# Cross attention in an fp32-accurate transformer layer: query sums made during the projections, loads reordered, output banks rescaled in place

**Profile.** The page is one execution under the profiler, slowest core; times in us unless marked ns, Lnnn a source line. Parts: engine busy times, 40 slices in busy tenths (PEclk is TensorE's granted clock), DMA queues, the critical chain, the costliest instruction groups (busy, mean ns, idle before and its releaser), DMA issues.

```text
span 1391.3 us, 17591 instructions
## 1 busy us (share of the span) xinstructions
PE 1342.9 (97%) x6228; PEld 1092.6 (79%) x6228; DVE 929.5 (67%) x1412; ACT 716.4 (51%) x1165; POOL 208.2 (15%) x252
## 2 busy tenths in 40 slices
PE   7999889999999999999999988999999999999999
PEld 6878767878878888787788876877777888888887
DVE  6666757567666657757567646686766676777665
ACT  3332435556665656745566652554533435666561
POOL 3003500000000000000000000344422013112023
PEclk9999999999999999999999998999999999999999
DMA  7466355474656657466474452900510456988766
GB/s 248 153 213 230 128 187 181 143 238 137 220 170 204 205 151 258 124 221 198 130 251 137 145 178 72 277 8 31 213 36 31 152 191 210 322 303 296 265 241 214
DMA packets 103032, 254.30 MB, mean 183 GB/s; under 512 B 10097, under 2 KB 56241, under 8 KB 89457
## 3 DMA queue, kind: packets, MB, share of 16 engines
q1 hardware_dynamic: 89280, 194.02, 43.0%
q0 software_dynamic: 10784, 48.93, 10.0%
q10 hardware_dynamic: 2880, 10.22, 1.9%
HBM read 210.67 MB, written 41.42 MB: 181 GB/s over the span
## 4 chain that ended last, share of the span: by engine, by line
PE 79%; DVE 9%; DMA 6%; issue 2%; SPq 2%; ACT 2%; POOL 1%; DVEq 0%; POOLq 0%; ACTq 0%
PE banks L37 21%; PE banks L39 20%; PE banks L38 20%; DMA b_p_in<-pt_dram 6%; PE a_banks L37 3%; PE a_banks L38 3%; PE a_banks L39 3%; PE banks L1184 2%; DVE b_k_lo L1604 2%; PE banks L1155 2%; PE banks L1168 1%; DVE V_lo L1609 1%; SPq L753 1%; DVE b_turned L1661 1%; DVE b_PT_lo L1620 1%
## 5 line engine op out<-in xcount | busy, mean ns | idle before, releaser
L37 PE MATMUL banks<-V_hi,b_PT_hi 128*128 128x512 f32 x512 | 204.1, 399 | 13.6 <-DVE b_PT_lo L1620 13.4
L38 PE MATMUL banks<-V_lo,b_PT_hi 128*128 128x512 f32 x512 | 201.3, 393 | 0.0
L39 PE MATMUL banks<-V_hi,b_PT_lo 128*128 128x512 f32 x512 | 201.1, 393 | 0.0
L37 PEld LDWEIGHTS banks<-V_hi,b_PT_hi 128*128 128x128 f32 x512 | 97.3, 190 | 41.4 <-DVE b_PT_lo L1620 21.7
L1339 ACT ACTIVATE b_PT_hi<-b_p_in 128x512 fp32r<-128x512 f32 x64 | 40.0, 625 | 168.9 <-DMA b_p_in<-pt_dram 168.9
L1620 DVE TENSOR_TENSOR b_PT_lo<-b_p_in,b_PT_hi 128x512 fp32r<-128x512 f32 x64 | 44.1, 689 | 119.5 <-ACT b_PT_hi L1339 119.5
L2712 DVE TENSOR_TENSOR e_lo<-e_raw,e_hi 128x1024 fp32r<-128x1024 f32 x80 | 96.2, 1242 | 33.2 <-ACT e_hi L2539 32.7
L39 PEld LDWEIGHTS banks<-V_hi,b_PT_lo 128*128 128x128 f32 x512 | 97.3, 190 | 20.7
L38 PEld LDWEIGHTS banks<-V_lo,b_PT_hi 128*128 128x128 f32 x512 | 97.5, 191 | 19.8
L839 POOL DMA_DIRECT2D b_s<-mask x32 | 23.2, 725 | 579.0 <-DVE b_turned L1661 576.0
L37 PE MATMUL banks<-b_k_hi,QT_hi 128*128 128x512 f32 x256 | 100.6, 393 | 5.3 <-DVE b_k_lo L1604 5.3
(11 more groups left out here) (359 smaller groups left out, 3269.8 us busy)
## 6 DMA issues: line engine op xcount, KB each, us to landing
b_v_raw<-kv SPq DMA_DIRECT2D x30, 1024.0 KB, 6.0
e_raw<-w_up SPq DMA_DIRECT2D x40, 512.0 KB, 5.0
e_raw<-w_down SPq DMA_DIRECT2D x40, 512.0 KB, 6.3
b_k_raw<-kv SPq DMA_DIRECT2D x19, 1024.0 KB, 5.3
raw<-kv SPq DMA_DIRECT2D x18, 1024.0 KB, 5.4
b_s<-mask POOLq DMA_DIRECT2D x32, 512.0 KB, 7.0
pt_dram<-b_turned SPq DMA_DIRECT2D x64, 256.0 KB, 2.6
b_p_in<-pt_dram SPq DMA_DIRECT2D x256, 64.0 KB, 4.7
```

What stands on the lines that cost most here:

```text
L37: pe.matmul(out, lhs_hi, rhs_hi, start=first, stop=False, skip_group_check=onto)
L38: pe.matmul(out, lhs_hi, rhs_lo, start=False, stop=False, skip_group_check=onto)
L39: return pe.matmul(out, lhs_lo, rhs_hi, start=False, stop=last, skip_group_check=onto)
```

**Old kernel.**

| | before |
|---|---|
| time, median of 3 | 1391.89 us |
| the profiled execution: its own time / its span | 1393.09 / 1391.3 us |
| PE busy | 1342.9 us (97%) |
| DVE busy | 929.5 us (67%) |
| ACT busy | 716.4 us (51%) |
| POOL busy | 208.2 us (15%) |
| copies of output banks to SBUF (ACT, L1350) | 64 x 1014 ns, 64.9 us |
| low parts of keys (DVE, L1604) | 62 x 1221 ns, 74.0 us |

**Computes.**

```python
x = x + _L0_xattn_ref(_layernorm(x, axis=-1), mask, ctx_2048, ctx_2048, Wq, bq, Wk, bk, Wv, bv)
# _L0_xattn_ref:
Q = jnp.einsum('bqe,fe->bqf', x, Wq) + bq
K_new = jnp.einsum('bqe,fe->bqf', x, Wk) + bk
V_new = jnp.einsum('bqe,fe->bqf', x, Wv) + bv
scores = jnp.einsum('bqe,bke->bqk', Q, K) * scale + attention_mask
attn = jax.nn.softmax(scores, axis=-1)
return jnp.einsum('bqk,bke->bqe', attn, V)
```

**Patch.** During the projections the query tiles are kept unsplit in two SBUF buffers; VectorE makes the four sums of query blocks from them (at the ends of groups 2 and 3), ScalarE and VectorE split the sums in groups 4 and 5. Before, GpSimd put the split query tiles together again and made the sums after group 3, and they were split within the first pair of chunks. The first differences of key blocks (ops 5 and 2) move ahead into group 5, with a buffer of their own, so that a copy of a key block from SBUF to SBUF goes. Loads of turned probabilities (`load_turned`) stand earlier in the transfer queue. In 4 of each 8 steps (tiles 0, 1, 2, 3 revisited two steps later, in the same banks) the banks are scaled where they are, without the copy to SBUF and back. At the end of the stage the order of the last splits and copies is another. The diff, cut to its core:

```diff
+        features = (X["kraw"][1], X["kraw"][0])
+        first, second = slice(0, 2 * P), slice(2 * P, 4 * P)
+        sums = (X["q1"], X["q2"], X["q3"], features[0][:, :, first])
+        splits = ((QT_hi[:, 0:4, first], QT_lo[:, 0:4, first]), X["q2_split"], X["q3_split"], X["q4_split"])
+        def biased_tile(o):
+            g, i = divmod(o, 4)
+            return tmp[:, o % 2, :] if g < 2 else features[g - 2][:, i, :]
+        def split_part(o, x):
+            return x[:, second] if o // 4 == 2 else x
...
-            q = lambda x, f, t: x[:, 4 * f:4 * f + 4, 2 * t * P:(2 * t + 2) * P]
-            done = X["combined"]
-            q3, q1, q2, q4 = X["q3"], X["q1"], X["q2"], X["q4"]
-            pool.wait_ge(out_lo, 4 * DB // 2)
-            pool.wait_ge(low_ready, 16)
-            for x, f, t in ((q3, 0, 0), (q1, 1, 0), (q2, 0, 1), (q4, 1, 1)):
-                pool.tensor_tensor(x[:, :, :], f32(q(QT_hi, f, t)), f32(q(QT_lo, f, t)), ALU.add).then_inc(done, 1)
-            pool.wait_ge(done, 4)
-            pool.tensor_tensor(q1[:, :, :], q1[:, :, :], q3[:, :, :], ALU.add).then_inc(done, 1)
-            pool.wait_ge(done, 5)
-            pool.tensor_tensor(q3[:, :, :], q2[:, :, :], q3[:, :, :], ALU.subtract).then_inc(done, 1)
-            pool.wait_ge(done, 6)
-            pool.tensor_tensor(q2[:, :, :], q1[:, :, :], q2[:, :, :], ALU.subtract).then_inc(done, 1)
-            pool.wait_ge(done, 7)
-            pool.tensor_tensor(q4[:, :, :], q4[:, :, :], q2[:, :, :], ALU.subtract).then_inc(done, 1)
...
+            def queries_hi(k):
+                act.wait_ge(summed, (2, 3, 1, 4)[k])
+                if k in (1, 2):
+                    act.wait_ge(weff_stored, 128)
+                if k == 3:
+                    act.wait_ge(out_lo, 4 * DB // 2 + 3)
+                act.activation(splits[k][0][:, :, :], sums[k][:, :, :], ACT.Copy).then_inc(out_hi, 1)
...
+            def sum_queries(k):
+                f0, f1 = features
+                s1, s2, s3, s4 = sums
+                out, in0, in1, op = ((s3, f0[:, :, second], f0[:, :, first], ALU.subtract),
+                                     (s1, f1[:, :, first], f0[:, :, first], ALU.add),
+                                     (s2, s1, f0[:, :, second], ALU.subtract),
+                                     (s4, f1[:, :, second], s2, ALU.subtract))[k]
+                dve.wait_ge(biased, 12 if k == 0 else 16)
+                if k:
+                    dve.wait_ge(summed, k)
+                dve.tensor_tensor(out[:, :, :], in0[:, :, :], in1[:, :, :], op).then_inc(summed, 1)
...
+                    for k in range(4):
+                        queries_lo(k)
...
+                    first_difference(0)
+                    first_difference(1)
...
+                    if o == 21:
+                        second_difference(0)
+                    if o == 22:
+                        second_difference(1)
                 if 2 * g + 3 < HALVES:
                     weights_lo(2 * g + 3)
+                if g == 2:
+                    sum_queries(0)
+                if g == 3:
+                    sum_queries(1)
+                    sum_queries(2)
+                    sum_queries(3)
                 if g == 0:
...
                     load_turned(n - 3)
                     load_turned(n - 2)
                     load_values(4 * s_ + 1)
+                    load_turned(n - 1)
                 store_turned(n)
                 store_turned(n + 1)
+                load_turned(n)
                 sp.wait_ge(split_done, split + 8)
                 if s_:
                     load_key("x2_again", s_)
-                    load_turned(n - 1)
-                load_turned(n)
+                load_turned(n + 1)
                 if not last:
-                    sp.wait_ge(b["prepared"], prepared_keys(s_, 4, 1))
...
                 load_values(4 * s_ + 2)
-                load_turned(n + 1)
                 store_turned(n + 2)
                 store_turned(n + 3)
+                load_turned(n + 2)
+                load_turned(n + 3)
                 if not last:
                     sp.wait_ge(split_done, split + 12)
                     load_key("y1", s_ + 1)
-                load_turned(n + 2)
...
-            sp.wait_ge(own["out_ready"], 24)
-            sp.wait_ge(own["biased"], 24)
-            sp.dma_start(v_raw[:, :, :].rearrange("p k n -> p (k n)"),
-                         raws[1][:, :, :].rearrange("p e n -> p (e n)")).then_inc(v_loaded, 16)
...
             def seed_rows(n):
                 c = n % PER_PAIR
-                act.wait_ge(b["acc_done"], n - 1)
-                act.activation(O_ps(n), resid[:, TILE_OF[c], :], ACT.Copy, scale=alpha[:, c:c + 1]).then_inc(b["seeded"], 1)
+                if TILE_OF[c] == TILE_OF[c - 2]:
+                    act.wait_ge(b["pv"], 2 * n - 2)
+                    act.activation(O_ps(n), O_ps(n), ACT.Copy, scale=alpha[:, c:c + 1]).then_inc(b["seeded"], 1)
+                else:
+                    act.wait_ge(b["acc_done"], taken(n - 2))
...
+            def first_half_of(s_):
                 n, j, vh = PER_PAIR * s_, 14 * s_, 4 * s_
-                if s_:
-                    values_hi(vh - 1)
-                    pt_hi(n - 4)
-                    take_rows(n - 5)
-                    seed_rows(n - 3)
+                values_hi(vh - 1)
+                pt_hi(n - 4)
+                seed_rows(n - 3)
                 keys_hi(j + 2)
                 keys_hi(j + 3)
                 copy_first(s_, 0)
                 copy_first(s_, 1)
-                if s_ == 0:
-                    queries_hi(0)
-                    queries_hi(1)
-                if s_:
-                    pt_hi(n - 3)
+                pt_hi(n - 3)
                 keys_hi(j + 4)
-                if s_:
-                    values_hi(vh)
-                    take_rows(n - 4)
-                    seed_rows(n - 2)
+                values_hi(vh)
+                take_rows(n - 4)
+                seed_rows(n - 2)
                 keys_hi(j + 5)
                 exps(n)
                 exps(n + 1)
-                if s_ == 0:
-                    queries_hi(2)
-                    queries_hi(3)
-                if s_:
-                    pt_hi(n - 2)
-                    take_rows(n - 3)
-                    seed_rows(n - 1)
+                pt_hi(n - 2)
+                take_rows(n - 3)
+                seed_rows(n - 1)
                 keys_hi(j + 6)
                 keys_hi(j + 7)
-                if s_:
-                    pt_hi(n - 1)
-                    take_rows(n - 2)
-                    seed_rows(n)
+                pt_hi(n - 1)
+                seed_rows(n)
                 keys_hi(j + 8)
                 keys_hi(j + 9)
                 pt_hi(n)
-                if s_:
-                    values_hi(vh + 1)
-                    take_rows(n - 1)
-                    seed_rows(n + 1)
+                values_hi(vh + 1)
+                seed_rows(n + 1)
...
+                if last:
+                    weights_hi(0)
                 exps(n + 6)
                 pt_hi(n + 3)
                 exps(n + 7)
-                if s_ < PAIRS_OF_CHUNKS - 1:
+                if last:
+                    weights_hi(1)
...
+            first_half()
+            second_half(0)
+            for s_ in range(1, PAIRS_OF_CHUNKS):
+                first_half_of(s_)
+                second_half(s_)
+            pt_hi(STEPS - 4)
             values_hi(4 * PAIRS_OF_CHUNKS - 1)
-            pt_hi(STEPS - 4)
-            take_rows(STEPS - 5)
             seed_rows(STEPS - 3)
-            weights_hi(1)
             pt_hi(STEPS - 3)
-            take_rows(STEPS - 4)
-            seed_rows(STEPS - 2)
-            pt_hi(STEPS - 2)
-            take_rows(STEPS - 3)
-            seed_rows(STEPS - 1)
-            pt_hi(STEPS - 1)
+            for n in (STEPS - 2, STEPS - 1):
+                pt_hi(n)
+                take_rows(n - 2)
+                seed_rows(n)
             take_rows(STEPS - 2)
-            take_rows(STEPS - 1)
...
+                    elif s_ == 0:
+                        dve.wait_ge(split_done, split + 2 + h + 1)
+                        dve.wait_ge(prepared, prepared_keys(0, 2, h))
+                        out, in0, in1 = x2, x2, X["t2"]
...
+            def first_half():
+                keys_lo(2)
+                combine(3, 0)
+                keys_lo(3)
+                keys_lo(4)
+                combine(4, 0)
+                keys_lo(5)
+                scored(0)
+                scored(1)
+                keys_lo(6)
+                turn(0)
+                keys_lo(7)
+                turn(1)
+                hold(0, 0, 0)
+                hold(0, 0, 1)
+                keys_lo(8)
+                hold(0, 1, 0)
+                hold(0, 1, 1)
+                keys_lo(9)
+                pt_lo(0)
...
             pt_lo(STEPS - 4)
             weights_lo(1)
-            for n in range(STEPS - 3, STEPS):
-                pt_lo(n)
```

(206 more changed lines are left out.)

52 lines of the change are left out of this document (15 added, 37 removed).

**Predicted.** The prediction took TensorE, busy 97% of the span, as the bound, so only its idle time and lower-clock time could go: 11 + 4 + 7 = 22 us off 1391.9 us, about 1370 us, range 1362 to 1380 us.

**Effect.** New time over old: 0.970, so faster.

The kernel after takes 1350.15 us (median of 4 runs, 1349.97 to 1351.47) against 1391.96 us before (4 runs, 1391.18 to 1395.9): a ratio of 0.970, 95% interval 0.968 to 0.972. The profiled execution took 1350.21 us with a span of 1348.4 us.

A forecast was written before the change was run, and what follows sets the result against it.

The forecast's parts named there:

- The steady part: Middle of the cross attention: earlier loads and fewer ScalarE copies shorten eleven waits for low parts of probabilities, gaining 4 us.
- all waits removed: Whole cross attention: the case that everything counted as removable goes, worth 30 us and giving 1362 us.
- the clock: Cost of TensorE's lower clock: some 2.4 us at the first pair of chunks, 1.4 us at the stage's end.
- The end: End of the cross attention: earlier weight splits and rows added before the last split remove two waits, gaining 7 us.
- The start: First pair of chunks: query splits and key differences moved into the projections fit behind matmuls, gaining 11 of 12.7 us.
- The strongest way to the other side: In-order VectorE and ScalarE queues delay TensorE in projections and eight pairs, 3 us each: about 1397 us; chance slower 0.03.

**Why the prediction was right in direction and wrong in size.**

The change gained 41.8 us. The main cause is the order of loads in the transfer queue: put back alone in the kernel after, it costs 17.9 us, and made alone in the kernel before, it gives 17.5 us. The new order at the end is worth 13.9 us and the new start 11.7 us, by runs that undid the one alone or left the other alone; scaling the output banks in place is worth nothing. "Delay" below is the distance between the starts of two matmuls less the usual 0.227 us, summed where it is over 0.1 us.

**The steady part (forecast 4 us, measured 15.7 us by the trace and 17.5 to 17.9 us by the runs): the step that failed.** The prediction named earlier loads and fewer copies on ScalarE together, and took 4 us of 9.6 us of waiting for low parts of probabilities, giving as its ground only that ScalarE is not the bound. It did not follow the wait to the loads. The chain of work in the kernel before does (start us, us, what; SPq is SP issuing a transfer):

```profile
297.12 2.21 DVE V_lo L1609
299.34 0.02 issue
299.36 0.33 SPq L740
...
299.79 0.39 SPq L753
...
301.33 7.42 DMA b_p_in<-pt_dram
308.75 0.02 issue
308.78 0.64 ACT b_PT_hi L1339
309.42 0.02 issue
309.44 0.70 DVE b_PT_lo L1620
```

L740 is a load of values, which waits for VectorE to be done with the values before (V_lo). The load of probabilities (L753) doesn't need those values, and its own waits (for the stored probabilities and a free buffer) pass at once; it only stands behind L740 in the queue. VectorE's work makes it late by the queue's order alone. A second place is built alike:

```profile
594.26 2.28 DVE b_k_lo L1604 x2
596.54 0.02 issue
596.56 0.33 SPq L732
...
596.99 0.40 SPq L753
```

Here the reload of a key block waits for the split of the keys, with two loads of probabilities behind it. With the old positions of these loads put back alone, the kernel took 1368.0 us against 1350.2; with the new positions alone in the kernel before, 1375.5 us against 1393.0. Moving only the load behind the values gave 11.0 us: near 300 us, that load was then issued 0.42 us behind the store in front of it (L745), and not 2.74 us behind. ScalarE's idle time for the loads before the split of probabilities fell from 168.9 us to 19.7 us (the group on the page before, then on the page after):

```profile
L1339 ACT ACTIVATE b_PT_hi<-b_p_in 128x512 fp32r<-128x512 f32 x64 | 40.0, 625 | 168.9 <-DMA b_p_in<-pt_dram 168.9
```

```profile
L1386 ACT ACTIVATE b_PT_hi<-b_p_in 128x512 fp32r<-128x512 f32 x64 | 39.6, 619 | 26.3 <-DMA b_p_in<-pt_dram 19.7 <-PE banks L39 6.6
```

The page before thus named the loads as what ScalarE waits for; the prediction's sum did not use it. The Trainium skill (DMA: Bandwidth & Descriptors, section Anatomy of one DMA — SWDGE (gpsimd) path) says that DMA engines do not wait on semaphores, the wait is on the issuing sequencer before dispatch. The trace agrees: SP issued L740 0.03 us after VectorE's split of values had ended, and L753 0.43 us behind L740.

**The measure of waiting: the second step that failed.** The prediction held that all waits removed would be 30 us, and set the lower end of its range, 1362 us, there. It took the idle time before matmuls, and 3.8 us for the clock, as the whole cost. Matmuls are on record for 0.39 us and start 0.227 us apart, so idle time misses 0.16 us of each wait and all of the small ones: in the steady part 9.6 us of idle time were 17.5 us of waiting weight loads and 15.7 us of delay. In the cross attention from 150 us on, waits and slower matmuls together were 45.4 us. The Trainium skill (Perfetto Trace Analysis, section Tensor Engine Instruction (MATMUL, LD_WEIGHTS)) says that the end of a TensorE instruction is estimated, not observed. No run here shows where a matmul really ends, but starts 0.227 us apart with 0.39 us on record for each show that the ends can't be added up.

**The end (forecast 7 us, measured 13.9 us): right mechanism, term mis-sized.** The waits of 3.8 us for the last splits of probabilities and of 2.9 us for the first normalized rows did go by reordering. A third one, 2.4 us for the split of the turned rows at 852 us, lay behind 850 us, where the prediction's rows end. And the sum had 1.4 us for the lower clock, behind the first wait alone, where the granted clock was 0.87 from 840 to 880 us too. At the higher of TensorE's two levels, 2.4 GHz, matmuls started 0.227 us apart and at the lower, 1.2 GHz, 0.43 us; each of the three waits had such a slow stretch behind it. With the old order at the end put back alone, the kernel took 1364.0 us against 1350.2. Which of the moved lines is worth what was not run.

**The start (forecast 11 us, measured 10.4 us by the trace, 11.7 us alone): right in mechanism and size.** It was that VectorE's queue holds query splits and key differences ahead of the low parts of keys that TensorE waits for, and that they fit behind the projections' matmuls. VectorE's timeline of the kernel before shows them there (L1699 key differences, L1616 query splits, L1604 low parts of keys):

```profile
161.62 2.36 DVE L1699 TENSOR_TENSOR b_k_raw<-raw,b_k_raw 128x1024 f32<-128x1024 f32 x2 [0.66 <-DMA b_v_raw<-b_k_raw]
163.90 2.36 DVE L1616 TENSOR_TENSOR b_q_lo<-b_q,b_q_hi 128x1024 fp32r<-128x1024 f32 x2
166.17 1.22 DVE L1604 TENSOR_TENSOR b_k_lo<-b_k_raw,b_k_hi 128x1024 fp32r<-128x1024 f32 x1
```

The 0.66 us is all that VectorE waited for the key block's copy, so little of the gain can lie in the dropped copy. VectorE's busy time from 120 to 160 us rose from 28.5 to 30.5 us, and TensorE was busy for all 40 us of it. With only the start of the change in place, the kernel took 1380.0 us against 1391.7. One wait of 2.5 us is left. One reading was wrong without cost: GpSimd's 29.94 us in that window did not go entirely, 6.59 us stayed, as only its query sums went. The splits and the differences were not run apart.

**The strongest way to the other side did not happen.** It was that sums in front of weight splits, or loads of probabilities in front of key loads, hold TensorE up. The projections ended no later (152.3 us, where two kernels with the old projections and new positions of loads ended them at 152.4 and 152.5 us), and from 200 to 800 us TensorE was never idle.

**Scaling the output banks in place: nothing.** The prediction said that the 30 us it saves on ScalarE are not themselves a gain; undone alone, the kernel took 1350.1 us against 1350.2 us.

**What to carry to other kernels.**

A transfer queue has an order too: a small load that waits for nothing is as late as the wait in front of it. Here moving one line gave 11.0 us, and taking 30 us of work off ScalarE gave nothing. Follow a chain past the engine that released the last wait, until it comes to something that was itself late. Size TensorE's waits by the distance between the starts of matmuls, or by counting matmuls in a window: both take in the small waits and the stretches at the lower clock, which idle time before matmuls leaves out.

**What was not expected of the hardware.**

The three waits at the end, 9.1 us of idle time before (3.8, 2.9 and 2.4 us), cost 15.0 us. The distances between the starts of matmuls show where: 10.6 us in steps that were over 0.3 us too long and 4.4 us in smaller ones, most of them between matmuls 0.43 us apart, at the lower clock. In the steady part that happened once, behind a wait of 2.05 us at 225 us, and cost 1.6 us. Behind a wait of 1.64 us at 310 us the matmuls came 0.33, 0.24 and 0.23 us apart, so there only the first was late.

A load of probabilities is four transfers of 64 KB. Issued just behind a 1 MB load of values, at 300 us of the kernel before, they landed 7.1 us after their issue (median of the four); issued just ahead of it, in the kernel with that one load moved, 6.4 us after. The median over all of them was 4.7 us before and 4.1 us after. So the move gains by the earlier issue, and little by a faster transfer.
